# A two-block transformer kernel: the eight dominant experts of the first block packed into six blocks of 128 rows

## The edit

The eight experts' hidden rows, 8 x 96 = 768, are laid on six blocks of 128 rows, so that an expert covers one block or parts of two (`pieces`, twelve pieces in all). The gate and up weights of all eight experts are loaded side by side into the room of the four slots (`wfu`), and the down weights into the room of `w0` (`wfd`), all before the stage. The token weights are now summed by group into `wT`, 8 groups on partitions by 512 tokens, and twelve DMAs write each group's row onto all the hidden rows that belong to it (`w_rows`). VectorE multiplies the hidden values by them before the down product, and the down products of all six blocks add up in two PSUM banks, from which VectorE adds once to `x`. Up products of three blocks stand before the turn of the weights and three behind it. The second block's experts keep their code, with other counts.

```diff
-        wgu = [sb(f"wgu{k}", [P, DC, 2, P]) for k in range(NB)]
-        wdn = [sb(f"wdn{k}", [P, D]) for k in range(NB)]
+        ffn_w = sb("ffn_w", [P, NB * (2 * DC * P + D)])
...
+        NF = G * I0 // P
+        wfu = ffn_w[:, 0:DC * 2 * G * I0].rearrange("p (c u i) -> p c u i", c=DC, u=2)
+        wfd = w0[:].rearrange("p w c d -> p (w c d)")[:, 0:NF * D].rearrange("p (b d) -> p b d", b=NF)
+        w_rows = [q[:].rearrange(r, p=P)[:, k * T:(k + 1) * T] for q, r in
+                  ((gate, "p t f -> p (t f)"), (scratch, "p t f -> p (t f)"), (o0T, "p c q -> p (c q)")) for k in range(2)]
+        wT = sb("wT", [G, T])
...
+        def pieces(e):
+            at = [e * I0, (e + 1) * I0]
+            if at[0] // P != (at[1] - 1) // P:
+                at.insert(1, at[1] // P * P)
+            return [(lo // P, lo % P, lo - e * I0, hi - lo) for lo, hi in zip(at, at[1:])]
...
             def l0_ffn():   # sync
-                for k in range(NB):
-                    load(k, k)
-                with sp.Fori(0, G // NB - 1) as i:
-                    for k in range(NB):
-                        n = i * NB + k
-                        sp.wait_ge(e_down, n + 1)
-                        load(n + NB, k)
+                sp.wait_ge(out0_projected, 1)
+                for n in range(G):
+                    e = sp.value_load(dom[0:1, n:n + 1], min_val=0, max_val=E0 - 1)
+                    sp.dma_start(wfu[:, :, :, n * I0:(n + 1) * I0], a["gu0"][bass.ds(e, 1), :, :, :, :].rearrange("n p c u i -> p (n c) u i"))\
+                      .then_inc(f_loaded, 16)
+                    for b, row, first, rows in pieces(n):
+                        sp.dma_start(wfd[row:row + rows, b, :], a["dn0"][bass.ds(e, 1), first:first + rows, :].rearrange("n p f -> p (n f)"))\
+                          .then_inc(f_loaded, 16)
+                sp.wait_ge(wT_ready, 1)
+                for n in range(G):
+                    for b, row, first, rows in pieces(n):
+                        sp.dma_start(w_rows[b][row:row + rows, :], wT[n:n + 1, :].unsqueeze(1).broadcast_to([1, rows, T]))\
+                          .then_inc(w_spread, 16)
...
             def l0_ffn():   # tensor
-                experts(0, 0, G, I0, False, weigh)
+                def up_rows(b):
+                    if b >= 3:
+                        pe.wait_ge(f_mixed, b - 2)
+                    for u in range(2):
+                        for c in range(DC):
+                            mm = pe.matmul(bank[2 * (b % 3) + u], wfu[:, c, u, b * P:(b + 1) * P], xnT[:, c, :],
+                                           start=(c == 0), stop=(c == DC - 1))
+                    mm.then_inc(e_projected, 1)
+                def down_rows(b):
+                    pe.wait_ge(hid_ready, b + 1)
+                    for t in range(TT):
+                        mm = pe.matmul(bank[6 + t // 2][:, (t % 2) * D:(t % 2 + 1) * D], hid[b % 4][:, tokens(t)], wfd[:, b, :],
+                                       start=(b == 0 and t % 2 == 0), stop=(b == NF - 1), skip_group_check=True)
+                        if t == 1:
+                            mm.then_inc(e_half_down, 1)
+                    mm.then_inc(e_down, 1)
+                pe.wait_ge(f_loaded, 16 * (G + sum(len(pieces(n)) for n in range(G))))
+                up_rows(0)
+                up_rows(1)
+                up_rows(2)
+                pe.wait_ge(sel_ready, 1)
+                for t in range(TT):
+                    mm = pe.transpose(bank[6][0:E0, t * P:(t + 1) * P], pr[:, t, :], ident)
+                mm.then_inc(sel_turned, 1)
+                pe.wait_ge(selT_ready, 1)
+                pe.matmul(bank[7][0:G, :], onehot[:], selT[:], start=True, stop=True).then_inc(w_summed, 1)
+                up_rows(3)
+                up_rows(4)
+                up_rows(5)
+                pe.wait_ge(wT_ready, 1)
+                for b in range(NF):
+                    down_rows(b)
...
+            def l0_ffn():   # scalar
+                for b in range(NF):
+                    act.wait_ge(e_projected, b + 1)
+                    if b >= 4:
+                        act.wait_ge(e_down, b - 3)
+                    act.activation(hid[b % 4], bank[2 * (b % 3)], ACT.Silu).then_inc(silu_ready, 1)
...
+            def l0_ffn():   # vector
+                def mix_rows(b):
+                    v.wait_ge(silu_ready, b + 1)
+                    v.tensor_tensor(hid[b % 4], hid[b % 4], bank[2 * (b % 3) + 1], ALU.mult).then_inc(f_mixed, 1)
+                def weigh_rows(b):
+                    v.wait_ge(f_mixed, b + 1)
+                    v.wait_ge(w_spread, 16 * sum(len(pieces(n)) for n in range(G)))
+                    v.tensor_tensor(hid[b % 4], hid[b % 4], w_rows[b], ALU.mult).then_inc(hid_ready, 1)
+                mix_rows(0)
+                mix_rows(1)
                 v.wait_ge(sel_turned, 1)
                 v.tensor_copy(selT[:], bank[6][0:E0, :]).then_inc(selT_ready, 1)
+                mix_rows(2)
                 v.wait_ge(w_summed, 1)
-                v.tensor_copy(we[:, :, 0:G], bank[5][:, 0:TT * G].rearrange("p (t g) -> p t g", t=TT)).then_inc(we_ready, 1)
-                v.wait_ge(we_ready, 1)
+                v.tensor_copy(wT[:], bank[7][0:G, :]).then_inc(wT_ready, 1)
+                mix_rows(3)
+                weigh_rows(0)
+                weigh_rows(1)
+                mix_rows(4)
+                weigh_rows(2)
+                weigh_rows(3)
+                mix_rows(5)
+                weigh_rows(4)
+                weigh_rows(5)
+                for h in range(2):
+                    own = slice(2 * h, 2 * h + 2)
+                    v.wait_ge((e_half_down, e_down)[h], NF)
+                    v.tensor_tensor(x[:, own, :], x[:, own, :], bank[6 + h].rearrange("p (t f) -> p t f", t=2), ALU.add)\
+                     .then_inc(e_added, (1, NF - 1)[h])
+                v.wait_ge(e_added, NF + 1)
```

More of the change, by code:

```diff
@@ L405, in build @@
         NB = 4
-        wgu = [sb(f"wgu{k}", [P, DC, 2, P]) for k in range(NB)]
-        wdn = [sb(f"wdn{k}", [P, D]) for k in range(NB)]
+        ffn_w = sb("ffn_w", [P, NB * (2 * DC * P + D)])
+        wgu = [ffn_w[:, k * 2 * DC * P:(k + 1) * 2 * DC * P].rearrange("p (c u i) -> p c u i", c=DC, u=2) for k in range(NB)]
+        wdn = [ffn_w[:, NB * 2 * DC * P + k * D:NB * 2 * DC * P + (k + 1) * D] for k in range(NB)]
+        NF = G * I0 // P
[4 more added lines that the diff above has]
+        wT = sb("wT", [G, T])
         hid = [kaT[:, 0, :], kaT[:, 1, :], qaT[:, 0, :], qaT[:, 1, :]]
@@ L431, in build @@
         w_summed = sem("w_summed")
+        f_loaded = sem("f_loaded")
+        wT_ready = sem("wT_ready")
+        w_spread = sem("w_spread")
+        f_mixed = sem("f_mixed")
         e_projected = sem("e_projected")
@@ L450, in tokens @@
             return slice(i * P, (i + 1) * P)
-        N1 = G if 3 in stages else 0
+        N1 = NF if 3 in stages else 0
+        def pieces(e):
[3 more added lines that the diff above has]
+            return [(lo // P, lo % P, lo - e * I0, hi - lo) for lo, hi in zip(at, at[1:])]
         R1 = 1 if 3 in stages else 0
@@ L516, in l0_ffn @@
             def l0_ffn():
-                def load(n, k):
-                    e = sp.value_load(dom[0:1, bass.ds(n, 1)], min_val=0, max_val=E0 - 1)
-                    load_expert(a["gu0"], a["dn0"], I0, e, k)
-                for k in range(NB):
-                    load(k, k)
-                with sp.Fori(0, G // NB - 1) as i:
-                    for k in range(NB):
-                        n = i * NB + k
-                        sp.wait_ge(e_down, n + 1)
-                        load(n + NB, k)
+                sp.wait_ge(out0_projected, 1)
[11 more added lines that the diff above has]
+                          .then_inc(w_spread, 16)
             def l1_xattn():
@@ L566, in l1_ffn @@
             def l1_ffn():
+                sp.wait_ge(e_down, NF)
                 for k in range(NB):
-                    if N1:
-                        sp.wait_ge(e_down, N1 - NB + k + 1)
                     load_expert(a["gu1"], a["dn1"], I1, k, k)
@@ L828, in l0_ffn @@
                 router(0, wr0, E0)
-                def weigh():
-                    pe.wait_ge(sel_ready, 1)
-                    for t in range(TT):
[L833 to L839, removed]
-                experts(0, 0, G, I0, False, weigh)
+                def up_rows(b):
[8 more added lines that the diff above has]
+                    pe.wait_ge(hid_ready, b + 1)
+                    for t in range(TT):
+                        mm = pe.matmul(bank[6 + t // 2][:, (t % 2) * D:(t % 2 + 1) * D], hid[b % 4][:, tokens(t)], wfd[:, b, :],
[19 more added lines that the diff above has]
+                    down_rows(b)
             def l1_ffn():
@@ L845, in l1_ffn @@
                 router(1, wr1, E1)
-                experts(N1, N1 // NB, E1, I1, True, lambda: pe.wait_ge(we_ready, R1 + 1))
+                experts(N1, 0, E1, I1, True, lambda: pe.wait_ge(we_ready, 1))
```

(4 more changed lines are left out.)

## The program it belongs to

```
top_val, top_idx = top_k(softmax(x @ gate_weight.T), 8)
top_val = top_val / sum(top_val)
w_tg = einsum('tk,tkg->tg', top_val, one_hot(merge_groups[top_idx], 8))   # 512 x 8
gu = gate_up_proj[dominant_experts]      # 8 experts, 2*96 x 256 each
dn = down_proj[dominant_experts]         # 8 experts, 256 x 96 each
gate, up = split(einsum('th,goh->tgo', x, gu), 2)
y   = einsum('tgi,ghi->tgh', silu(gate) * up, dn)
out = einsum('tg,tgh->th', w_tg, y)
```

## Where the time went without the edit

| what | before |
|---|---|
| time, median of 3 runs | 1004.5 us (1004.38 to 1012.45) |
| the profiled execution's own time | 1010.7 us |
| its span in the trace | 1008.8 us |
| mean granted TensorE clock | 0.951 |
| TensorE matmul busy (PE) | 933.5 us, 93% |
| TensorE weight load busy (PEld) | 640.7 us, 64% |
| VectorE busy (DVE) | 422.0 us, 42% |
| ScalarE busy (ACT) | 434.2 us, 43% |
| GpSimd busy (POOL) | 34.4 us, 3% |
| DMA | 58.16 MB, 58 GB/s over the span |
| chain that ended last | PE 80%, ACT 6%, DVE 5%, DMA 5% |

### One profiled run, no edit

The page is one execution under the profiler, slowest core; times in us unless marked ns, Lnnn a source line. Parts: engine busy times, 40 slices in busy tenths (PEclk is TensorE's granted clock), DMA queues, the critical chain, the costliest instruction groups (busy, mean ns, idle before and its releaser), DMA issues.

```text
span 1008.8 us, 26794 instructions
## 1 busy us (share of the span) xinstructions
PE 933.5 (93%) x11104; PEld 640.7 (64%) x11104; DVE 422.0 (42%) x905; ACT 434.2 (43%) x767; POOL 34.4 (3%) x56
## 2 busy tenths in 40 slices
PE   4999998899999799699999999999999996779997
PEld 3899997566776655355656666666666664555654
DVE  3676767444443645232323232323232323433534
ACT  1666661222322211455566556555565563331110
POOL 0111110000000000000000000000000000200000
PEclk9999997799999899899999999999999998768999
DMA  3222222011112003223333232333333313001221
GB/s 116 59 58 59 58 53 90 1 68 58 42 45 86 0 24 123 41 50 70 71 53 76 53 77 56 75 65 75 65 75 60 59 25 95 1 1 31 89 68 37
DMA packets 57522, 58.16 MB, mean 58 GB/s; under 512 B 13148, under 2 KB 53596, under 8 KB 56284
## 3 DMA queue, kind: packets, MB, share of 16 engines
q1 hardware_dynamic: 57436, 56.87, 23.9%
HBM read 41.81 MB, written 0.52 MB: 42 GB/s over the span
## 4 chain that ended last, share of the span: by engine, by line
PE 80%; ACT 6%; DVE 5%; DMA 5%; SPq 2%; issue 2%; POOL 0%; DVEq 0%; POOLq 0%
PE banks L921 10%; PE banks L789 9%; PE banks L868 8%; PE banks L889 6%; PE banks L936 6%; PE banks L735 6%; PE banks L796 4%; PE banks L697 4%; DMA qaT<-r_heads 4%; ACT wa L1271 3%; PE banks L772 3%; PE banks L753 3%; PE banks L690 3%; PE banks L644 2%; PE banks L653 2%
## 5 line engine op out<-in xcount | busy, mean ns | idle before, releaser
L1271 ACT ACTIVATE wa<-banks 128x1024 f32<-128x1024 f32 x192 | 186.1, 1021 | 135.0 <-PE banks L921 135.0
L921 PE MATMUL banks<-q1bd,k1n 32*128 32x256 f32 (+1 forms) x1664 | 120.6, 404 | 13.0 <-ACT wa L1271 6.0
L889 PE MATMUL banks<-w,big 128*32 128x256 f32 x1664 | 109.7, 383 | 0.0
L868 PE MATMUL banks<-big,w 128*32 128x384 f32 (+1 forms) x1024 | 103.6, 524 | 0.0
L936 PE MATMUL banks<-wa,big 128*32 128x128 f32 x3072 | 101.5, 273 | 0.0
L921 PEld LDWEIGHTS banks<-q1bd,k1n 32*128 32x128 f32 (+1 forms) x1664 | 75.0, 182 | 37.9 <-ACT wa L1271 14.1
L936 PEld LDWEIGHTS banks<-wa,big 128*32 128x32 f32 x3072 | 87.5, 110 | 15.3 <-issue 1.0
L789 PE MATMUL banks<-xnT,wgu 128*128 128x512 f32 (+1 forms) x200 | 92.5, 617 | 0.0
L889 PEld LDWEIGHTS banks<-w,big 128*32 128x32 f32 x1664 | 50.2, 110 | 59.1 <-issue 38.6
L1616 DVE COPY big<-banks 128x256 f32<-128x256 f32 x100 | 42.4, 424 | 100.6 <-PE banks L889 99.8
L789 PEld LDWEIGHTS banks<-xnT,wgu 128*128 128x128 f32 (+1 forms) x200 | 37.7, 190 | 46.6 <-issue 46.0
(11 more groups left out here) (247 smaller groups left out, 1242.5 us busy)
## 6 DMA issues: line engine op xcount, KB each, us to landing
big<-in_ctxT SPq DMA_DIRECT2D x24, 384.0 KB, 4.6
qaT<-r_heads SPq DMA_DIRECT2D x96, 96.0 KB, 3.3
wa<-in_wa SPq DMA_DIRECT2D x8, 1024.0 KB, 4.9
wgu<-in_gu SPq DMA_DIRECT2D x17, 256.0 KB, 2.6
big<-in_ctxT SPq DMA_DIRECT2D x8, 512.0 KB, 4.6
qaT<-r_heads SPq DMA_DIRECT2D x32, 128.0 KB, 4.0
ctx_k<-in_ctxT SPq DMA_DIRECT2D x27, 128.0 KB, 2.1
ctx_v<-in_ctxT SPq DMA_DIRECT2D x26, 128.0 KB, 2.1
```

The costliest lines, as they stand in the source:

```text
L868: mm = pe.matmul(key_bank(n, m)[own, 0:w], w1[:, 1, c, m * P + q * QR:m * P + (q + 1) * QR], ctxc[j][:, :, c, :], start=(c == 0), stop=(c ...
L889: mm = pe.matmul(value_bank(b, t)[own], ctxc[j][:, t - CHUNK[j], c, own], w1[:, 2, c, :], start=(c == 0), stop=(c == DC - 1), skip_group_c ...
L921: mm = pe.matmul(bank[4 + q][0:keys, m * 256:(m + 1) * 256], k1n[j % 2][own, m, o:o + keys], q1bd[u][own, m, :, :].rearrange("p h q -> p ( ...
L1271: act.activation(p1_half(t, m)[0:keys, :], pair[2 + m][0:keys, :], ACT.Exp, scale=HD1 ** -0.5).then_inc(p1_ready, 1)
```

## Expected

TensorE was taken to set the pace in the first experts' stage (48.61 us); the stage would end 8.9 us earlier, less about half a microsecond for the clock: 1004.5 - 8.4 = 996.1, expected 996 us, range 991.5 to 1002.5.

## Measured

Run time went up by 4.1%.

| | before | with the change |
|---|---|---|
| time, median of 4 runs | 1005.12 us | 1047.62 us (1042.34 to 1052.97) |
| ratio to before | | 1.0406, 95% interval 1.0334 to 1.0478 |
| the profiled execution's own time | 1010.7 us | 1047.78 us |
| its span | 1008.8 us | 1046.0 us |
| mean granted TensorE clock | 0.951 | 0.928 |

The kernel became slower by 42.5 us in the medians. The two profiled executions differ by 37.2 us in span, and all of that lies in the changed stage. From its first up product to the next stage's first product it took 399.23 - 350.62 = 48.61 us before and 436.92 - 350.31 = 86.61 us after, 38.0 us more. What follows it took 609.6 us before and 609.1 us after. The profiled execution before was 5.6 us above its median and the one after at its median, so the medians lie further apart than the two profiles.

What follows compares the result with a forecast made beforehand.

Steps and rivals of the forecast that it cites:

- the term for the spreads: Before the down products: one queue issues twelve spreads 0.7 us apart, the last lands 4.6 us after issue, at 378.7.
- Those nearest rows: Profile rows used to price the new spreads: issues 0.7 us apart, last landing 4.6 us after its issue.
- The way to the other side: Twelve spreads served at a third of assumed speed: weights some 15 us later, about 1011 us; slower by over 1%: 0.06.
- The gain of the packing: First experts' stage: six blocks replace eight experts, one pair less of up and down products, 6.87 + 3.46 = 10.33 us.
- with nothing between them: First experts' stage before: waits run over up and down products without gaps, 6.87 and 3.46 us per two experts.
- The sum of the stage: Changed stage: TensorE idle about 4 us, down products 10.4 us more, end at 390.3, or 8.9 us earlier.
- 0.5 us for the clock: Changed stage: about half a microsecond taken off the gain for a lower clock after TensorE's gap.
- The half microsecond that it saw lost where ScalarE waits for a buffer: During the changed stage's down products: half a microsecond lost to ScalarE's wait for a buffer.
- The next stage: After the changed stage: loads queued at about 374 should have landed; the layer norm keeps its length, hidden as before.

## Looking back

### Why the prediction was wrong

The kernel was forecast at 996 us, 8.4 us faster, and took 1047.62 us against 1005.12, slower by 4.1% (interval 3.3% to 4.8%).

**The main cause of the result** is the rate at which the token weights leave the eight partitions of `wT`. Each spread reads one partition 32 to 96 times, the twelve of them 1.57 MB, and they landed 57.4 us after the first issue, at 27.4 GB/s. The down products wait for all twelve, so TensorE stood idle for 48.6 us. With the twelve DMAs and their waits left out the same kernel took 992.21 us against 1004.45; with the same twelve DMAs reading another buffer, each row from a partition of its own, 996.37 us.

**The step that failed** is the term for the spreads: twelve issues 0.7 us apart and 4.6 us for the last to land, priced by the spreads of the second cross attention, 13 us in all. The chip took 57.4. Those nearest rows were DMAs inside the on-chip memory that also repeat their source, so they looked alike; but they read 16 partitions 8 times each, while the new ones read one partition up to 96 times. With one source partition for each row the term measured 9.6 us, and with eight source partitions four apart 11.6 us, so 13 us would have been near for such sources. Twelve spreads from 16 neighbouring partitions, like the nearest rows, were not run. The first two issues did come 0.67 us apart; from the fourth on, each lasted about as long as the spread two before it needed to drain at 27 GB/s.

**The way to the other side** named the mechanism, reads of one partition up to 96 times, and undersized it: weights about 15 us later and 1011 us. They came at 422.9 us instead of the forecast 378.7, 44 us later. No row was at hand for a large transfer from one partition, and the row of the profile's page that repeats one partition moves 32 KB in 2.8 us, too little to show a rate. A step with a whole-stage wait behind it, priced by a row with another source, deserved more than 6% for slower.

**Neighbouring partitions share the limit**; the eight-source runs show it. Eight neighbouring partitions gave 49 GB/s and 1018.32 us; partitions 0, 4, ... 28, with the same number of reads from each, gave 153 GB/s and 993.97 us. One partition gave 27.4 GB/s, eight neighbours less than twice that. By the Trainium skill, SBUF — State Buffer, section "Door 1: The DMA port swizzle", four neighbouring partitions share one port (with the four that lie 32 further on), at 27.2 GB/s a port: one source partition reaches one port, partitions 0 to 7 two, and 0 to 28 by fours eight. The traces agree with the first at 27.4 GB/s. The 49 GB/s of the neighbours is a tenth under the 54 that two such ports would give (an estimate from that page's figure), which stays open. The 153 GB/s was measured with the issues 0.6 to 0.9 us apart, so it need not be the limit of eight ports. That exactly four partitions share is the page's statement; the runs show only that eight neighbours are held back and partitions four apart are not.

**The gain of the packing** was sized rightly. One pair of experts less was put at 10.33 us, and a stage without the idle time comes to about 13 us less by the prediction's terms (8.9 earlier, with 4.1 us of idle time in it). With the spreads left out the stage took 35.95 us against 48.61, 12.7 us less. The gain beyond the pair comes from a place that the prediction took for gap-free, "with nothing between them". In the kernel before, TensorE stood idle for 1.3 us after the product that sums the weights, and the first pair's down products, partly at the lower clock (mean 0.68), took 5.38 us against 3.46:

```profile
362.88 5.38 PE banks L796 x16
```

The other three blocks' up products now fill this place.

**The sum of the stage.** 35.95 us without the spreads, 48.6 us of idle time, and 6.04 - 3.45 = 2.6 us because the first two blocks' down products began at a granted clock of 0.50 and took longer than the next two's, make 87.2 us; 86.61 were measured. The prediction had 0.5 us for the clock. The half microsecond that it saw lost where ScalarE waits for a buffer shows in the kernel without the spreads (0.35 us idle) and is hidden in the changed kernel by the slower down products.

**The next stage** kept its place, as forecast: its loads were queued behind the slow spreads, at 411 instead of 374 us, but were not on the chain, and the rest of the kernel after the stage took 609.1 us against 609.6. The medians differ by 42.5 us and the two profiled stages by 38.0. The difference fits the choice of execution: the profiled one before took 1010.7 us, 5.6 above its median of 1005.12, and the one after 1047.78, at its median. Such a drift can be seen between two traces. With half the columns spread, the rest of the kernel behind the stage took 601.2 us, 7.9 less than in the changed kernel, and 7.0 of them lie in the second block's attention: the same work at a granted clock of 0.81 there and 0.63 here. The profiled execution of the kernel before had 0.67.

### What to carry to other kernels

Price a DMA inside the on-chip memory by what it reads as well as by its bytes: a source of one partition repeated onto many got 27 GB/s here, and 1.57 MB cost 57 us, where twelve transfers of the same size from many partitions cost 10. If values must go from a few partitions to many, let the sources lie apart (every fourth partition gave three times the rate of neighbours) and read several of them in each DMA. In this kernel a hidden row needs the weights of one group only, so a spread reads one partition as long as each group's weights lie in one; the fast runs left the right weights out, and a layout that is both right and fast was not run. When a row priced from the trace carries the forecast, check that its source and destination have the same shape as the new one, not only its size.

### What the runs showed of the hardware that was not expected

- The DMA share does not show a rate: 0.86 to 0.91 stood beside 27 to 28 GB/s with one source partition, and 0.46 beside both 49 and 153 GB/s with eight. Read it together with the rate.
- The share was about half with eight source partitions whatever the rate. By the Trainium skill, DMA: Bandwidth & Descriptors, section "Why a DMA increments its semaphore by 16 and not by 1", a transfer is split over the largest number of engines up to 16 that divides the slowest dimension of both access patterns, which is eight for eight sources. The 0.46 beside 0.90 agrees with that; the engines were not counted one by one.
- A short idle gap of TensorE can be followed by the lower clock. With every fourth partition TensorE was idle for 2.8 us before the down products, and the first block's took 3.60 us (granted clock 0.68 from 378 to 382 us). With a partition for each row it was idle for 0.8 us, and they took 1.98 us (1.00). So the stage took 40.7 us against 37.0, although the spreads took only 2.0 us more from first issue to last landing. In the kernel before, an idle time of 1.3 us, shortly after one of 0.8 us, was followed by the lower clock too (0.68 over the first pair's down products).
- The second block's attention took 43.9 to 50.9 us in the kept traces for the same work, with a granted clock of 0.85 to 0.63. That explains most of the difference between the profiled executions outside the changed stage.
